# Splitting the scaled values straight from PSUM, and the first group's chain in halves

### What is the reference?

```python
x = x + attn(layernorm(x), W, b)
#   attn = einsum('bij,bjk->bik', softmax(q @ k.T / 128, axis=1), v)
x = x + ffn(layernorm(x), w_up, w_down)
#   ternary_linear(x, w) = einsum('bsd,fd->bsf', x / (rms(x) + 1e-8), ternary(w));  h = gelu(...)
```

### What was edited?

For the middle groups `v_s` is no longer written but for its last tile. ACT writes `v_hi` tile by tile from `psV`, with the reciprocals as its scale, and DVE writes `v_lo` tile by tile from `psV` by one multiply and subtract. S_W falls to 2^8 so that no further constant is needed. ACT makes the high part `p_hi` 1 ahead of the next group's `xT_hi`, and `v_hi` ahead of `p_hi` 2; DVE takes the reciprocals ahead of `add_attention`.

For group 0 the transposes, the splits, the keys and their splits go by halves of 256 tokens in separate banks. Its `x` comes by two transfers, DVE takes the variance's part of `roots` for groups 0 and 1, ACT the row sums of the weights, and DVE's program before stage 1 is in another order. Three statements of the feed-forward loop change places.

```diff
-S_W = 2.0**12
+S_W = 2.0**8
...
+
+        HALF = TOKENS // 2
+        halves = (slice(0, HALF), slice(HALF, TOKENS))
+        first_xT = (psT[:, 0:HALF], psV[:, 2:4, :].rearrange("p t d -> p (t d)"))
+        first_k = (psO[:, 0:2, :].rearrange("p t d -> p (t d)"), psS[3][:, 0:HALF])
...
-            sp.dma_start(x[:, 0, :], x_v[0]).then_inc(x_loaded[0], 16)
+            sp.dma_start(x[:, 0, 0:2 * D], x_v[0][:, 0:2 * D]).then_inc(x_loaded[0], 16)
...
+            act.dma_start(x[:, 0, 2 * D:], x_v[0][:, 2 * D:]).then_inc(x0_rest_loaded, 16)
...
+            def row_sums():
+                act.wait_ge(w_loaded, 16)
+                for m in range(3):
+                    last = nc.scalar.activation(w_copy[:, m, :], w_nat[:, m, :], ACT.Copy, accum_out=w_rows[:, m:m + 1])
+                last.then_inc(rows_ready, 1)
+
+            def first_x_head(h):
+
+                act.wait_ge((t_half, t_done)[h], 1)
+                nc.scalar.activation(xT_hi[:, 0, halves[h]], first_xT[h], ACT.Copy,
+                                     bias=S_N).then_inc((xhi_half, xhi_ready)[h], 1)
+
+            def first_kq_head(h):
+                act.wait_ge((k_half, k_done)[h], 1)
+                nc.scalar.mul(kq_hi[:, halves[h]], first_k[h],
+                              1.0 / (S_N * S_M)).then_inc((kqhi_half, kqhi_ready)[h], 1)
...
             def v_head(s):
-                act.wait_ge(vs_ready, s + 1)
-                nc.scalar.copy(v_hi[:, s % 2, :, :], v_s[:, s % 2, 0:P_SPLIT, :]).then_inc(vhi_ready, 1)
+                act.wait_ge(rsum_ready, s + 1)
+                act.wait_ge(v_done, s + 1)
+                for t in range(P_SPLIT):
+                    nc.scalar.activation(v_hi[:, s % 2, t, :], psV[:, t, :], ACT.Copy, scale=rsums[:, t:t + 1])
+                nc.scalar.activation(v_s[:, s % 2, P_SPLIT, :], psV[:, P_SPLIT, :], ACT.Copy,
+                                     scale=rsums[:, P_SPLIT:TILES]).then_inc(vhi_ready, 1)
...
+            row_sums()
             augment_weights()
             weight_sums()
             key_query_head()
-            x_head(0)
+            first_x_head(0)
+            first_x_head(1)
             value_weight_head()
-            kq_head(0)
+            first_kq_head(0)
+            first_kq_head(1)
             x_head(1)
-            for s in range(A_END):
+            exp(0, 0)
+            kq_head(1)
+            exp(0, 1)
+            exp(0, 2)
+            exp(0, 3)
+            x_head(2)
+            for s in range(1, A_END):
...
                     exp(s, 3)
+                    p_head(s, 1)
                     x_head(s + 2)
-                    p_head(s, 1)
+                    v_head(s)
                     p_head(s, 2)
-                    v_head(s)
...
+            def first_roots(n):
+                u = n % 4
+                pool.wait_ge(var_ready, n + 1)
+                nc.gpsimd.tensor_tensor(rstd[:, u, :], mv[:, u, 2, :], m_half[:, :], ALU.pow).then_inc(rstd_done, 1)
...
-            roots(0)
+            first_roots(0)
             apply_norm(0)
-            roots(1)
+            first_roots(1)
             apply_norm(1)
+            roots(2)
+            apply_norm(2)
             pool.wait_ge(thresholds_ready, 1)
             compare_below(0)
-            roots(2)
-            apply_norm(2)
+            pool.wait_ge(thresholds_ready, 1)
             compare_below(1)
...
+            def shifted_variance(n):
+
+                u = n % 4
+                dve.wait_ge(stats_ready, n + 1)
+                nc.vector.tensor_scalar(nmean[:, u, :], mv[:, u, 0, :], -1.0, None, ALU.mult)
+                nc.vector.tensor_scalar(mv[:, u, 2, :], mv[:, u, 1, :], LN_EPS, S_N**-2, ALU.add,
+                                        ALU.mult).then_inc(var_ready, 1)
+
...
+            def weight_shifts():
+                dve.wait_ge(rows_ready, 1)
+                nc.vector.scalar_tensor_tensor(out=w_shift[:, :], in0=w_rows[:, :], scalar=-1.0 / D,
+                                               in1=b_share[:, :], op0=ALU.mult, op1=ALU.add).then_inc(shift_ready, 1)
...
+            def first_x_rest(h):
+                dve.wait_ge((xhi_half, xhi_ready)[h], 1)
+                nc.vector.scalar_tensor_tensor(out=xT_lo[:, 0, halves[h]], in0=first_xT[h], scalar=S_N,
+                                               in1=xT_hi[:, 0, halves[h]], op0=ALU.add,
+                                               op1=ALU.subtract).then_inc((xlo_half, xlo_ready)[h], 1)
+
+            def first_kq_rest(h):
+                dve.wait_ge((kqhi_half, kqhi_ready)[h], 1)
+                nc.vector.scalar_tensor_tensor(out=kq_lo[:, halves[h]], in0=first_k[h], scalar=1.0 / (S_N * S_M),
+                                               in1=kq_hi[:, halves[h]], op0=ALU.mult,
+                                               op1=ALU.subtract).then_inc((kqlo_half, kqlo_ready)[h], 1)
+
+            def key_query_rest():
+                dve.wait_ge(mscale_ready, 1)
+                dve.wait_ge(mhi_ready, 1)
+                nc.vector.scalar_tensor_tensor(out=m_lo[:, :], in0=psS[0][:, 0:P], scalar=scl[:, M_SCALE:M_SCALE + 1],
+                                               in1=m_hi[:, :], op0=ALU.mult, op1=ALU.subtract).then_inc(m_split, 1)
...
+            def reciprocal_sums(s):
+                dve.wait_ge(exp_done, 4 * s + 4)
+                if s >= 2:
+                    dve.wait_ge(vhi_ready, s - 1)
+                nc.vector.reciprocal(rsums[:, :], psums[:, :]).then_inc(rsum_ready, 1)
+
             def divide_values(s):
-                dve.wait_ge(exp_done, 4 * s + 4)
-                nc.vector.reciprocal(rsums[:, :], psums[:, :]).then_inc(rsum_ready, 1)
+                reciprocal_sums(s)
                 dve.wait_ge(rsum_ready, s + 1)
                 dve.wait_ge(v_done, s + 1)
                 nc.vector.scalar_tensor_tensor(
@@ -605,8 +736,12 @@
 
             def v_rest(s):
                 dve.wait_ge(vhi_ready, splits(s))
-                nc.vector.tensor_tensor(v_lo[:, s % 2, :, :], v_s[:, s % 2, 0:P_SPLIT, :], v_hi[:, s % 2, :, :],
-                                        ALU.subtract).then_inc(vlo_ready, 1)
+                dve.wait_ge(rsum_ready, s + 1)
+                for t in range(P_SPLIT):
+                    last = nc.vector.scalar_tensor_tensor(out=v_lo[:, s % 2, t, :], in0=psV[:, t, :],
+                                                          scalar=rsums[:, t:t + 1], in1=v_hi[:, s % 2, t, :],
+                                                          op0=ALU.mult, op1=ALU.subtract)
+                last.then_inc(vlo_ready, 1)
 
...
+            first_stats((0, 1))
+            first_stats((2, 3))
+            bias_shares()
             combine_stats(0)
-
-            dve.wait_ge(consts, 1)
-            dve.wait_ge(w_loaded, 16)
-            nc.vector.tensor_reduce(part[:, 0:3], w_nat[:, :, :], AX.X, ALU.max,
-                                    apply_absolute_value=True).then_inc(part_max, 1)
-            dve.wait_ge(part_max, 1)
-            dve.wait_ge(b_ready, 1)
-            nc.vector.tensor_tensor(part[:, 0:3], part[:, 0:3], b_abs[:, :], ALU.max).then_inc(part_ready, 1)
-            nc.vector.tensor_reduce(w_rows[:, :], w_nat[:, :, :], AX.X, ALU.add).then_inc(rows_ready, 1)
-            dve.wait_ge(rows_ready, 1)
-            nc.vector.scalar_tensor_tensor(out=w_shift[:, :], in0=w_rows[:, :], scalar=-1.0 / D, in1=b_share[:, :],
-                                           op0=ALU.mult, op1=ALU.add).then_inc(shift_ready, 1)
-
-            dve.wait_ge(pe_prep, 1)
-            nc.vector.reduce_max(mcol[:, :], psW[:, 0:P], AX.X).then_inc(mcol_ready, 1)
-            dve.wait_ge(mcol_ready, 1)
-            nc.vector.tensor_scalar(diag[:, 0:3], ident[:, 0:3], mcol[:, 0:1], None, ALU.mult).then_inc(diag_ready, 1)
+            weight_maxima()
+            shifted_variance(0)
+            weight_shifts()
+            with_biases()
+            token_stats(1)
+            column_maxima()
+            maxima_diagonal()
             apply_norm(0)
...
             combine_stats(1)
...
-            x_rest(0)
+            totals()
+            shifted_variance(1)
+            total_reciprocals()
+            exp_scale()
+            out_scale()
+            key_scale()
+            token_stats(2)
+            value_scale()
+            first_x_rest(0)
+            key_query_rest()
+            first_x_rest(1)
+            apply_norm(1)
+            combine_stats(2)
+            first_kq_rest(0)
+            first_kq_rest(1)
+            value_weight_rest()
+            x_rest(1)
+            maximum(0, 0)
+            maximum(0, 1)
+            exp_bias(0, 0)
+            maximum(0, 2)
+            maximum(0, 3)
+            exp_bias(0, 1)
             thresholds()
...
-            dve.wait_ge(vscale_ready, 1)
...
-            token_stats(2)
-            apply_norm(1)
-            kq_rest(0)
-            combine_stats(2)
-
-            for s in range(A_END):
+            kq_rest(1)
+            token_stats(3)
```

(232 more changed lines are left out.)

31 lines of the change are left out of this document (removed).

### What does the profiler show before the change?

How to read it: one execution, slowest core, us unless ns; L and a number is a source line. 1 busy time by engine, 2 the same in 40 slices (tenths; PEclk the granted TensorE clock), 3 DMA queues, 4 the chain that set the end, 5 groups by cost and what they waited for, 6 DMA issues and landing times.

```text
span 128.7 us, 3393 instructions
## 1 busy us (share of the span) xinstructions
PE 118.1 (92%) x1209; PEld 87.7 (68%) x1209; DVE 118.0 (92%) x416; ACT 87.8 (68%) x187; POOL 88.0 (68%) x149
## 2 busy tenths in 40 slices
PE   4895988999999999999996997999999999999990
PEld 1262454958759587595874974797878878697980
DVE  2889789989999998999999998899999999988993
ACT  3091293976959779596792989939495959596500
POOL 2339898338889787889799669747779697603340
PEclk9999999999999999999999999999999999999999
DMA  3991000000000000000000000000201102020204
GB/s 123 329 368 59 0 0 0 5 0 0 5 0 5 0 5 0 0 3 0 5 0 0 0 5 0 0 0 5 84 26 60 45 36 84 5 81 5 84 0 163
DMA packets 3040, 5.12 MB, mean 40 GB/s; under 512 B 464, under 2 KB 848, under 8 KB 3024
## 3 DMA queue, kind: packets, MB, share of 16 engines
q1 hardware_dynamic: 2880, 4.92, 10.7%
q10 hardware_dynamic: 144, 0.00, 0.1%
HBM read 2.82 MB, written 2.10 MB: 38 GB/s over the span
## 4 chain that ended last, share of the span: by engine, by line
DVE 45%; PE 18%; issue 12%; POOL 11%; ACT 9%; DMA 2%; DVEq 0%; POOLq 0%; ACTq 0%
DVE psQ L588 9%; DVE xT_lo L564 5%; POOL xn L450 4%; DVE bn L533 4%; DVE v_s L601 4%; DVE v_lo L608 4%; PE psO L940 4%; POOL rms L471 3%; DVE x L613 3%; DVE h_lo L630 3%; PE psO L927 3%; DVE x L657 3%; ACT prob L336 2%; ACT psS L351 2%; DMA x<-in_x 2%
## 5 line engine op out<-in xcount | busy, mean ns | idle before, releaser
L450 POOL TENSOR_SCALAR xn<-x,nmean,rstd 128x128 f32<-128x128 f32 x56 | 25.4, 465 | 7.3 <-DVE rstd L623 5.5
L336 ACT ACTIVATE prob<-psS,nbias,scl 128x512 f32<-128x512 f32 x32 | 24.6, 776 | 5.9 <-DVE nbias L593 5.9
L456 POOL TENSOR_TENSOR p_lo<-prob,p_hi 128x512 f16<-128x512 f32 x18 | 20.5, 1158 | 6.7 <-ACT p_hi L342 6.7
L630 DVE SCALAR_TENSOR_TENSOR h_lo<-h_hi,psS 128x512 f16<-128x512 f16 x32 | 20.6, 679 | 1.0 <-ACT h_hi L358 0.8
L588 DVE TENSOR_REDUCE psQ<-psS 128x1 f32<-128x512 f32 x32 | 20.7, 688 | 0.6 <-PE psS L910 0.6
L351 ACT ACTIVATE psS<-psS 128x512 f32<-128x512 f32 x32 | 17.7, 598 | 1.2 <-PE psS L955 1.2
L358 ACT ACTIVATE h_hi<-psS 128x512 f16<-128x512 f32 x32 | 17.7, 624 | 0.0
L533 DVE BATCH_NORM_STATS2 bn<-x 128x6 f32<-128x128 f32 x64 | 13.7, 277 | 1.9 <-DMA x<-in_x 1.9
L924 PE MATMUL psO<-v_hi,p_hi 128*128 128x128 f16 x72 | 13.4, 220 | 1.5 <-DVE v_lo L608 1.3
L471 POOL TENSOR_TENSOR rms<-meansq,p_half 128x4 f32<-128x4 f32 x7 | 7.0, 1006 | 10.1 <-DVE on_diag L641 10.1
L438 POOL TENSOR_TENSOR root<-mv,p_half 128x8 f32<-128x8 f32 x8 | 13.1, 1637 | 0.7
(11 more groups left out here) (148 smaller groups left out, 343.4 us busy)
## 6 DMA issues: line engine op xcount, KB each, us to landing
x<-in_x SPq DMA_DIRECT2D x8, 256.0 KB, 5.1
out<-x SPq DMA_DIRECT2D x7, 256.0 KB, 2.0
ffn_w<-in_w_up_t SPq DMA_DIRECT2D x1, 256.0 KB, 4.3
ffn_w<-in_w_down_t SPq DMA_DIRECT2D x1, 256.0 KB, 4.7
out<-x SPq DMA_DIRECT2D x2, 128.0 KB, 1.7
w_nat<-in_w SPq DMA_DIRECT2D x1, 192.0 KB, 2.9
b_col<-in_b_cols ACTq DMA_DIRECT2D x1, 1.5 KB, 3.0
```

Of the source, the lines that this page charges most:

```text
L336: nc.scalar.activation(prob[:, s % 2, j, :], psS[j][:, :], ACT.Exp, bias=nbias[:, j:j + 1], scale=scl[:, EXP_SCALE:EXP_SCALE + 1], accum_o ...
L450: last = nc.gpsimd.tensor_scalar(xn[:, n % 2, t * D:(t + 1) * D], x[:, n % GROUPS, t * D:(t + 1) * D], nmean[:, u, t:t + 1], rstd[:, u, t: ...
L456: nc.gpsimd.tensor_tensor(p_lo[:, s % 2, j, :], prob[:, s % 2, j, :], p_hi[:, s % 2, j, :], ALU.subtract).then_inc(plo_pool, 1)
L630: nc.vector.scalar_tensor_tensor(out=h_lo[:, s % 2, c, :], in0=h_hi[:, s % 2, c, :], scalar=-1.0 / S_H, in1=psS[c][:, :], op0=ALU.mult, op ...
```

### How long did it take before?

| what | value |
|---|---|
| time, median of 3 runs | 130.28 us (130.13 to 130.29) |
| profiled execution: its time / its span | 130.51 us / 128.7 us |
| PE busy | 118.1 us (92%) |
| DVE busy | 118.0 us (92%) |
| ACT busy | 87.8 us (68%) |
| POOL busy | 88.0 us (68%) |
| granted PE clock | 1.00 over the whole span |

### What was predicted before the run?

The prediction took PE and DVE as both close to full in the middle stages, with the weighting waiting for `v_lo`; 1.0 + 0.7 + 1.3 = 3.0 us gave 127.3 us, 8 times in 10 between 125.4 and 129.4.

### What happened to the run time?

New time over old: 0.9848, so faster.

The changed kernel took 128.47 us (median of 4 runs, 128.41 to 128.62) beside 130.28 us for the kernel before: a ratio of 0.9848, 95% interval 0.9803 to 0.9894. The profiled execution took 128.41 us, 2.10 us less than the one of before.

A forecast was written before the change was run, and what follows sets the result against it.

The forecast's parts named there:

- the three terms: The forecast gains: 1.0 us in stage 7, 0.7 us in the five other stages, 1.3 us at the start.
- the start: Before the middle stages: earlier statistics, variance on DVE and group 0's halves shorten the chain by 1.6, counted as 1.3 us.
- the middle stages: Five stages besides stage 7: 0.7 us gained of the remaining 1.1 us that weight loads wait for `v_lo`.
- Stage 7: Last attention stage: dropping `v_s` (0.69) and a cheaper `v_lo` (0.36) gain 1.0 us, nearly all on the path.
- The forecast price of the new `v_lo`: DVE's three tiles of 128 columns from PSUM should take 0.8 us, in place of a subtraction of 1.16 in stage 7.
- The feed-forward stages: After stage 7: they keep their work, and the swapped statements should move nothing.
- The way to the other side: ACT's copies and later `p_hi` 2 delay POOL, about 0.3 us in six stages; start's gain eaten; 131 us; slower: 0.10.

### Why was the prediction right, and where it was not?

The forecast was a gain of 3.0 us, and the medians gave 1.8. The time still fell into the range because the range reaches 2.1 us to the slower side; of the three terms two were of about the right size, and the third came out with the wrong sign.

The main cause of the result is two gains that add up. In the profiled executions the start gave 1.40 us and the middle stages 1.08 us, and each was put in alone: the kernel before with the new start alone took 129.39 us with its middle stages unchanged (39.52 us, 39.48 before), and with the middle part alone it took 129.40 us with middle stages of 38.40 us, just those of the changed kernel. Stage 7 gave 0.30 us back.

**The start, forecast at 1.3 us, gave 1.40, or 1.07.** The 1.40 us are against the profiled execution of the kernel before. In the kernel with the middle part alone the same old start came 0.33 us earlier, and the three matmuls that keep PE warm from 5.9 us on took 1.14 us there instead of 1.49; against that one the gain is 1.07 us. By the medians, the new start alone gained 0.9 us (129.39 and 130.28), or 1.2 us against the runs of before taken beside it (130.56). So the size was about right, and no closer than that. The sum of its terms was not tested one by one; with group 0's chain whole again, 0.78 us were lost, so the halves are more than half of it. One wait is new there: the thresholds are read from the values' bank, and PE stands 1.0 us before the values of group 0:

```profile
PE psV L1037 <- DVE scl L697: 1.0, 1, 1.0
```

The values of group 0 so begin at 15.90 us, hardly ahead of the 15.96 us of before, though the first scores were 1.36 us ahead. The lead returns in the main because PE, from there, runs without the waits for group 2's normed rows and `xT_lo` (0.56 and 0.33 us) that it had before.

**The middle stages, forecast at 0.7 us, gave 1.08.** The mechanism was right, the term too small: the prediction took 0.7 of the 1.1 us that the weight loads stood before `v_lo` in five stages, and nearly all of it came. From its first matmul of the values to its first of the weighting PE took 0.88 or 0.89 us in each of these stages before and 0.67 or 0.68 us after, which makes 1.05 of the 1.08 us. What is left is PE's own pace: it is busy for 38.29 of 38.50 us, its weight loads wait 1.0 us in all for normed rows, and the middle stages took 38.40 to 38.44 us in every kernel with the split in the new order. With the old values' path in the new order the kernel took 131.49 us, and its middle stages 41.51 us, so it is the split that pays; the whole loss there sits in one stage, in which PE stood 1.84 us for DVE's normed rows. The split in the old order was not tried.

The forecast price of the new `v_lo`, 0.8 us, was right (0.77 to 0.86). What the three tiles also bring is a steady time. By the view of the tile, before and in the changed kernel (ns: least, median, most):

```profile
L608 DVE TENSOR_TENSOR v_lo<-v_s,v_hi x6: 667/1129/1281, 29.4 to 69.2; 128x384 f16<-128x384 f32 x6
...
L741 DVE SCALAR_TENSOR_TENSOR v_lo<-psV,rsums,v_hi x18: 335/342/344, 27.0 to 67.3; 128x128 f16<-128x128 f32 x18
```

The old subtraction, with both inputs in SBUF, took between 0.67 and 1.28 us, and it was the longer, the more of POOL's `p_lo` ran beside it: 0.26 us of it beside the shortest, 0.87 beside the longest. The Trainium skill, page "SBUF — State Buffer", section "Who interferes with whom", says that a DVE instruction with two SBUF inputs contends with a GpSimd instruction that reads SBUF, and one with at most one such input, outside the two-port modes, does not; the trace agrees, with 335 to 344 ns over all 18 tiles of the new form, which has one input in PSUM and ran beside `p_lo` too (from 50.28 to 51.14 us beside 50.66 to 51.82).

**Stage 7, forecast to gain 1.0 us, lost 0.30. This is the step that failed**: "In stage 7 that is 0.69 + 0.36, or 1.0 us, nearly all on the path." The prediction subtracted DVE's work from the wait (0.69 us for `v_s`, 0.36 for a cheaper `v_lo`) and did not ask what else the diff puts in front of `v_lo`, and what it puts behind it.
- In front: ACT makes `p_hi` 1 ahead of group 8's `xT_hi`, so DVE stands 0.71 us before `xT_lo`, which is ahead of `v_lo`. That eats the 0.69 us of `v_s` whole: `xT_lo` begins 1.75 us after the start of group 8's transposes, before and after. Only the cheaper `v_lo` came, 0.85 us instead of 1.23, or 0.38 us (the 1.16 us that the forecast went by was the part of the 1.23 on the chain of work). With `xT_hi` first again in stage 6 alone, DVE stood 0.23 us instead of 0.71, and stage 7 took 8.06 us instead of 8.54.
- Behind: `v_lo` is now read from `psV`, so the values of group 7, which ran ahead of the wait before, must wait for it too, and their 0.68 us come after the wait. With these values in another bank stage 7 took 7.87 us.

The 0.38 us that came less the 0.68 that went behind the wait are the 0.30 us that stage 7 lost. The two remedies, 0.48 and 0.67 us, are 1.15 of the 1.3 us that were missed; they were not run together. In the middle stages the same two orders cost PE next to nothing. There `v_lo` ends 3.3 to 3.7 us after the start of the stage's transposes, and PE, which also has keys to make, begins the values after 3.7 us. In stage 7 there are no keys, PE comes to the values after 3.0 us, and `v_lo` ends after 4.68. One reason for the 4.68 stayed as it was: the diff moves `v_lo` ahead of the second maximum in the middle stages, but in stage 7 DVE still does both maxima first (1.2 us). Moving it there too was not tried.

**The feed-forward stages** were forecast not to move: 55.04 us before, 55.12 us after. **The way to the other side**, that ACT's copies hold up POOL and its normed rows the transposes, did not occur: PE's waits for POOL's rows are 0.5 us over the whole changed kernel, 1.8 us before.

### What carries over to other kernels?

When a value is no longer copied out but read from its PSUM bank by two more engines, the bank is held until the last of them: look at every stage for what must be written there next, and at the stage with the least other work first. Try a new order with and without the lighter operation it was made for: the order alone cost 2 us in the middle stages here, all in one stage. And where an engine stands at the same place in every stage and is nearly full otherwise, take the whole of those waits as the gain: they summed to 1.1 us here, and 1.08 came.

### What did the runs show of the hardware?

PE's rate in the first microseconds differs from execution to execution in the same code. The matmuls that keep PE warm ahead of the first keys, by the timeline of the changed kernel, three and then four of 512 columns:

```profile
6.05 0.81 PE L989 MATMUL psS<-big 128*128 128x512 f16 x3
...
8.28 1.03 PE L989 MATMUL psS<-big 128*128 128x512 f16 x4
```

The same in the kernel with group 7's values in another bank, where this part is the same:

```profile
5.98 1.49 PE L995 MATMUL psS<-big 128*128 128x512 f16 x3
...
9.79 1.63 PE L995 MATMUL psS<-big 128*128 128x512 f16 x4
```

There PE ran at the slower of its two levels, 1.2 GHz, until some point after 9.8 us, by the time of a matmul, though the view by stretch gives a granted clock of 1.00 from the start; in the changed kernel it ran at 2.4 GHz by 6.05 us. In both, PE had run eight such matmuls from 1.72 us on, in the same 3.59 us, and then stood for 0.51 us in the changed kernel and 0.42 in the other. Its chain to the first scores then came 1.4 us later (12.77 instead of 11.36 us). The Trainium skill, page "TensorE: Matmul & The Clock Gate", section "Wait — 56ns, not 53.3ns?", gives 426.7 ns from start to start for 512 columns at the slower level and 215.7 ns at the faster; the trace agrees, with (1.49 - 0.63) / 2 = 0.43 us and (0.81 - 0.38) / 2 = 0.21 us, where 0.63 and 0.38 us are single matmuls of these two profiles. The profiled execution of the kernel before was at the slower level in these three matmuls too, with 1.49 us from 5.92 us on. That is why stages were compared here and not whole times alone.

DVE can stand while POOL's `p_lo` runs. In the kernel before, the six subtractions for `v_lo` took 0.67, 0.77, 1.03, 1.23, 1.28 and 1.28 us, and `p_lo` ran beside them for 0.26, 0.37, 0.62, 0.81, 0.86 and 0.87 us: without that time all six come to 0.40 to 0.42 us. DVE's normed rows of group 7, four tiles from SBUF to SBUF, took 1.11 us in the changed kernel, beside POOL's power operation, with 0.34 us a tile. With the old values' path in the new order they took 2.03 us: three tiles took 0.34 us again, and the one that began at 56.93 us, as `p_lo` did at 56.95 us for 1.15 us, took 1.26.
